# A graph block on one core: a reordered table stage, quarter pieces in the dense layers, token groups of 14 and 11, and the first layer's norm on ScalarE and GpSimd

## The chip, the core and the metric

The kernel runs on one core of a Trainium2 chip. The core has engines that run side by side, each working through its own queue in order: TensorE (PE, matrix products; PEld is its weight load), VectorE (DVE), ScalarE (ACT), GpSimd (POOL), and SyncE (SP), which issues most of the transfers. They wait for each other through semaphores. The metric is the device time of one execution in microseconds; lower is better.

## What is computed

A graph network (three layers), an attention block and a mixture of experts over 3125 nodes of 256 features, with 50,000 edges sorted by destination:

```python
xn = layernorm(x)
h = xn                                            # graph network, l = 0, 1, 2
    agg = segment_sum(h[src], dst, 3125)
    z = (1 + eps[l]) * h + agg
    m = relu(z @ W1[l] + b1[l]) @ W2[l] + b2[l]
    h = relu(layer_norm(m + h) * gamma[l] + beta[l])
x = x + h + mix(xn)                               # mix: attention and an MLP
t = layernorm(x)                                  # mixture of experts, top 2 of 8
    out = t + sum over chosen e of weight_e * (gelu(t @ w1[e] + b1[e]) @ w2[e] + b2[e])
x = x + out
```

## The kernel before

The nodes are 25 tiles of 125 rows. The engines' programs are written out by hand: each engine has a loop `for turn in range(TURNS)`, and in each turn it does its share for the tiles that are due. Queue order is the order of the calls inside a turn; `due(l, turn)` gives the tiles whose first product in layer `l` (`FIRST[l][t]`) falls in that turn.

**Start and mix.** Up to about 259 us: input norm, attention and MLP.

**Table stage** (turns 0 to about 34). A dense adjacency table (25 x 25 blocks of 125 x 125 edge counts, fp8) is built from the edge list. For each destination tile `j`, VectorE makes one-hot arrays (`sources`, `two_columns`, `four_columns`, `edge_places`, `ranks`, L1194 to L1241), TensorE ranks and permutes the edges (`rank` L719, `permute` L731), and then, in seven groups of up to four source tiles, VectorE compares (`places`, L1251), TensorE multiplies one-hot by one-hot (`count`, L740), and ScalarE stores the block (`evict`, L1686). `places(g)` needs two buffers back from `count(g - 2)`, `count(g)` needs two banks back from `evict(g - 2)`. Beside the groups, TensorE already sums the first layer's neighbours (`first_sums`, L757), VectorE adds them to the node (`first_add`, L1267), and the first layer's MLP runs for a tile: `mlp1` (L798), `relu1` on ScalarE, `mlp2` (L812), `pre_ln` on VectorE (row addition L1287 and the statistics L1291, L1292), the root of the variance on GpSimd (`ln_rs`, L1812 and L1813), `ln` on VectorE (two passes, L1298 and L1299), `relu2` on ScalarE (L1703, L1705), `h_T` (transposition, L824) and `z_next` (L1710), and on GpSimd `h_low` (L1889), the low half of the next layer's operand.

**Dense layers 1 and 2.** Neighbour sums are products of table and features (`dense`, L781): seven blocks of four tiles (the last has one) times two feature halves, each in two pieces of 13 and 12 source tiles. A turn holds one piece and, in most turns, one tile of the same MLP and norm. A piece waits until its source tiles are ready (`l_lo`). In layer 1 VectorE folds the table and checks it (`fold`, `judge`; TensorE transposes the verdict at L936). In layer 2 a finished tile becomes a token: `x2` (added to the mix and its statistics), GpSimd's `tok_rs`, `tok_n` (L1355), `tok_T` (L840), `tok_lg` (router product, L851).

**Routing and experts.** Tokens are routed in two groups of tiles, `TOKEN_GROUPS`. When a group's logits are there, VectorE chooses (`choose`, L1365 to L1377), TensorE counts positions (`token_ranks`, L861), VectorE places (`place`), GpSimd scatters the rows to memory (`scatter`, L1918, two for each tile, issued in the turn loop by `some_scatters`). The rows of each group are worked through in units of 128 rows, 64 in both groupings: load, `unit_T` (L876), `unit_1` (L886), gelu, `unit_2` (L897); VectorE copies each unit's weights (`unit_w`, L1428) and adds the second bias (`unit_y`, L1435). GpSimd, behind its last scatter, adds the tokens to the output rows (`tok_acc`, L1924, 25 passes), then gathers each tile's two results (`gather`, L1935); VectorE combines (`combine`), the first group between the second group's units, the second at the end.

The order that the change touches, VectorE's turn in the table stage:

```python
places(t0, 0)
for t in due(0, turn - 1):
    pre_ln(0, t)
edge_places(j - 1); places(t0, 1); rank_max(j - 1); places(t0, 2); ranks(j - 1)
for t in due(0, turn - 1):
    ln(0, t)
places(t0, 3); first_add(j - 7); places(t0, 4) ... places(t0, 6)
```

## Time and profile before

| | us |
|---|---|
| median of three runs | 1309.65 |
| lowest and highest run | 1303.31, 1311.4 |
| the profiled execution | 1310.96 |
| its span, first to last instruction | 1308.8 |
| TensorE busy | 1050.5 (80%) |
| VectorE busy | 683.9 (52%) |
| GpSimd busy | 420.7 (32%) |
| ScalarE busy | 349.2 (27%) |

The profile is one execution. A timeline row gives start, duration, engine, line, operation, tiles and count; in square brackets stands how long the engine had been idle and what released it. Durations of matrix products are modelled: products are pipelined, so one's end overlaps the next one's start by some tenths of a microsecond. Idle time of an engine that is not the bottleneck costs nothing.

### The profile page before, as it was taken

What the parts mean: (1) busy time and instruction counts of PE and PEld (TensorE: products, weight loads), DVE (VectorE), ACT (ScalarE), POOL (GpSimd) and SP (SyncE); (2) the same over time, 40 slices, a digit from 0 to 9 for tenths busy, and PEclk for the clock granted to TensorE, in tenths of its full rate; (3) what the DMA queues carried; (4) which work ended last, traced back from release to release, by engine and by line L of the source; (5) the groups of instructions that cost most, each with busy time, mean ns of one, the idle gap of its engine ahead of it and who ended that gap; (6) DMA issues with size and microseconds to landing.
All of it is one profiled execution on the core that took longest, in us unless ns stands there. A gap on an engine that the chain in (4) does not pass through costs nothing.

```text
span 1308.8 us, 20756 instructions
## 1 busy us (share of the span) xinstructions
PE 1050.5 (80%) x7252; PEld 796.8 (61%) x7252; DVE 683.9 (52%) x1603; ACT 349.2 (27%) x1052; POOL 420.7 (32%) x649
## 2 busy tenths in 40 slices
PE   2969999969877778787998999999987647969820
PEld 2738999848766666675454556555554546858720
DVE  2855332399788787642564333134554344545632
ACT  1403332234434334331111223011111112424410
POOL 2438554000010110111122233113333751686445
PEclk8858999959999999999999999999997768889965
DMA  4410110080000000011100000400000232635534
GB/s 131 131 46 3 13 41 21 24 274 1 2 2 1 1 2 1 1 56 45 29 1 1 1 1 2 125 1 1 2 1 7 71 115 65 173 108 164 149 117 110
DMA packets 71601, 66.59 MB, mean 51 GB/s; under 512 B 26498, under 2 KB 67806, under 8 KB 71319
## 3 DMA queue, kind: packets, MB, share of 16 engines
q1 hardware_dynamic: 58695, 52.30, 13.1%
q0 software_dynamic: 12800, 12.92, 3.9%
q8 instruction: 61, 1.00, 0.3%
q14 instruction: 45, 0.37, 0.1%
HBM read 40.70 MB, written 32.78 MB: 56 GB/s over the span
## 4 chain that ended last, share of the span: by engine, by line
PE 63%; DVE 14%; POOL 8%; issue 7%; DMA 4%; ACT 3%; SPq 1%; POOLq 0%; DVEq 0%
PE bank L781 19%; PE bank L757 7%; PE bank L812 5%; PE bank L697 5%; PE bank L705 5%; PE bank L798 4%; POOL xs_rows L1918 4%; PE bank L886 4%; PE bank L897 3%; DVE tokens L1251 3%; POOL arena L1935 2%; PE bank L740 2%; DVE tokens L1241 2%; PE bank L679 2%; DMA tokens<-in_x 1%
## 5 line engine op out<-in xcount | busy, mean ns | idle before, releaser
L1812 POOL TENSOR_SCALAR small<-small 125x1 f32<-125x1 f32 x150 | 40.3, 268 | 626.4 <-DVE small L1292 549.7
L757 PE MATMUL bank<-arena,HsA 125*128 125x250 fp8e4 (+1 forms) x1300 | 161.4, 269 | 3.7 <-DVE zT L1267 3.7
L781 PE MATMUL bank<-arena,HsA 125*128 125x500 fp8e4 (+1 forms) x700 | 140.4, 357 | 0.0
L781 PE MATMUL bank<-arena 125*128 125x500 fp8e4 (+1 forms) x700 | 138.9, 354 | 0.0
L1287 DVE TENSOR_TENSOR work<-bank,rows_area 125x256 f32<-125x256 f32 x75 | 31.8, 424 | 186.2 <-PE bank L812 181.3
L757 PEld LDWEIGHTS bank<-arena,HsA 125*128 125x128 f16 x1300 | 117.9, 99 | 15.0 <-issue 3.8
L1686 ACT ACTIVATE arena<-bank 125x500 fp8e4<-125x500 f32 (+1 forms) x175 | 91.6, 545 | 94.2 <-PE bank L740 93.8
L740 PE MATMUL bank<-tokens 128*128 128x125 f16 x625 | 67.8, 229 | 56.8 <-DVE tokens L1251 53.7
L1697 ACT ACTIVATE work<-bank,small 128x125 f32<-128x125 f32 x150 | 46.5, 361 | 228.0 <-PE bank L798 228.0
L781 PEld LDWEIGHTS bank<-arena,HsA 125*128 125x128 f16 x700 | 65.0, 100 | 67.3 <-issue 3.7
L781 PEld LDWEIGHTS bank<-arena 125*128 125x128 f16 x700 | 63.7, 97 | 66.4 <-issue 1.9
L1251 DVE TENSOR_TENSOR tokens<-tokens 128x1024 f16<-128x1024 f16 x150 | 100.6, 686 | 3.6 <-PE bank L740 3.4
L812 PE MATMUL bank<-work 128*125 128x256 f32 x300 | 85.4, 408 | 12.0 <-ACT work L1697 9.6
L1813 POOL TENSOR_TENSOR small<-small 125x1 f32<-125x1 f32 x150 | 89.7, 598 | 12.5
L740 PEld LDWEIGHTS bank<-tokens 128*128 128x128 f16 x625 | 43.9, 102 | 80.2 <-DVE tokens L1251 67.6
L886 PE MATMUL bank<-arena 128*128 128x128 f32 x512 | 75.8, 295 | 18.3 <-issue 11.9
L798 PEld LDWEIGHTS bank<-zT,work 128*128 128x128 f32 x600 | 80.4, 199 | 8.0 <-issue 3.8
L798 PE MATMUL bank<-zT,work 128*128 128x125 f32 x600 | 82.6, 282 | 3.2 <-ACT work L1697 3.2
L1935 POOL DMA_INDIRECT arena<-ys_rows,work x50 | 65.5, 1311 | 56.2 <-issue 36.5
L886 PEld LDWEIGHTS bank<-arena 128*128 128x128 f32 x512 | 68.9, 209 | 22.7 <-issue 14.1
L1918 POOL DMA_INDIRECT xs_rows<-tokens,work x50 | 65.6, 1313 | 38.4 <-issue 27.5
L697 PEld LDWEIGHTS bank<-arena 128*128 128x128 f32 x600 | 72.5, 195 | 1.6
(246 smaller groups left out, 1765.5 us busy)
## 6 DMA issues: line engine op xcount, KB each, us to landing
arena<-xs_rows SPq DMA_DIRECT2D x64, 128.0 KB, 3.0
ys_rows<-arena SPq DMA_DIRECT2D x64, 128.0 KB, 2.9
xs_rows<-in_x SPq DMA_DIRECT2D x2, 3125.0 KB, 20.0
arena<-in_L_ffn_w SPq DMA_DIRECT2D x16, 256.0 KB, 3.8
h_rows<-rows_area SPq DMA_DIRECT2D x5, 625.0 KB
acc_rows<-tokens SPq DMA_DIRECT2D x5, 625.0 KB
tokens<-acc_rows SPq DMA_DIRECT2D x5, 625.0 KB
out_x<-rows_area SPq DMA_DIRECT2D x25, 125.0 KB
```

What stands on the lines that cost most here:

```text
L697: i = mm(o, lhsT=fc1[:, k, m * 128:(m + 1) * 128], rhs=hmT[:, t % 2, k, :], start=(k == 0), stop=(k == KD - 1))
L740: i = mm(bank[2 + n % 2][:, tile_cols(ii)], lhsT=oh[:, n % 2, ii, :], rhs=oh[:, n % 2, 4 + ii, 0:P], start=True, stop=True)
L757: ins = mm(bank[4 + f][:, 0:w * P], lhsT=HsA[:, i, part, f * 128:(f + 1) * 128], rhs=table[:, at:at + w, i, :], start=(i == 0 and part == ...
L781: ins = mm(bank[b][:, 0:w * P], lhsT=hs_of(l)[:, i, part, f * 128:(f + 1) * 128], rhs=table[:, 4 * c:4 * c + w, i, :], start=(i == 0 and p ...
L798: i = mm(bank[6][:, tile_cols(m)], lhsT=W1[:, k, m * 128:(m + 1) * 128], rhs=zT[:, k, tile_cols(t)], start=(k == 0), stop=(k == KD - 1))
L812: i = mm(bank[7][0:P, 0:D], lhsT=tTs[:, n % 2, k, :], rhs=W2[:, k, :], start=(k == 0), stop=(k == KD - 1))
L886: i = mm(bank[1 + q % 2][:, m * 128:(m + 1) * 128], lhsT=wcur[:, q % 3, k * D + m * 128:k * D + (m + 1) * 128], rhs=xT[:, q % 2, k, :], st ...
L1251: v.tensor_tensor(oh[:, n % 2, :, :].rearrange("p c (n w) -> p c n w", w=2), pairs(Vd[:, j % 2, 8 * g:8 * g + 8, :], 64), in_pairs(iota1, ...
L1686: a.activation(table[:, j, 4 * g:4 * g + w, :].rearrange("p i d -> p (i d)"), bank[2 + n % 2][0:P, 0:w * P], ACT.Copy, scale=0.125, satura ...
L1813: return g.tensor_tensor(r, e, half[0:P, :], ALU.pow)
L1918: g.indirect_dma_start(out=xs_drams[n], out_offset=bass.IndirectOffsetOnAxis(ap=pos[:, k, t:t + 1], axis=0), in_=tok[:, t, :], in_offset=N ...
L1935: g.indirect_dma_start(out=yg[:, t % 4, k, :], out_offset=None, in_=ys_drams[n], in_offset=bass.IndirectOffsetOnAxis(ap=pos[:, k, t:t + 1] ...
```

## The change

- **Table stage, order.** TensorE's `mlp2` moves from the head of the turn behind group 2's sums, `h_T` from group 3 to group 5. On VectorE `first_add` moves up behind `places(t0, 0)`, `pre_ln` moves down behind `ranks`, `ln(0, t)` goes. On ScalarE `relu2` and `z_next` move behind the last eviction.
- **First layer's norm.** GpSimd computes the root and minus mean times root (`nb`), ScalarE scales and shifts (`normed`), GpSimd multiplies by gamma and adds beta (two passes over 125 x 256).
- **Quarter pieces.** Each dense piece is split in two (7, 6, 6 and 6 source tiles); a layer has 56 turns in place of 28, and after its first four tiles one tile in every second turn. Layer 1's first turn is 29 in place of 31. Units: one a turn in place of two.
- **Groups** of 14 and 11 tiles in place of 12 and 13 (35 and 29 units in place of 31 and 33). The first group's scatters come three a turn, one a turn in the last eight turns of layer 2, behind the bias additions of the turn.
- **Loads.** The eight loads of the second bias move behind the late experts' loads and get their own semaphore, for which `unit_y(0)` waits.
- `token_ranks` moves behind the turn's units.

```diff
-TOKEN_GROUPS = [12, 13]
+TOKEN_GROUPS = [14, 11]
...
-        DENSE = 4 * NC
-        AT = [0, NT + 6, NT + 6 + DENSE]
-        FIRST = [[t + 9 for t in range(NT)]] + [[AT[l] + t + 6 - (t >= 8) - (t >= 16) for t in range(NT)] for l in (1, 2)]
+        DENSE = 8 * NC
+        AT = [0, NT + 4, NT + 4 + DENSE]
+        FIRST = [[t + 9 for t in range(NT)]] + [[AT[l] + (12 + t if t < 4 else 8 + 2 * t) for t in range(NT)] for l in (1, 2)]
...
-        UNITS_A_TURN = 2
+        UNITS_A_TURN = 1
...
-        PIECES = [(0, 0, 0), (0, 1, 0), (1, 0, 0), (1, 1, 0), (0, 0, 1), (0, 1, 1), (1, 0, 1), (1, 1, 1)]
-        PIECES += [(c, f, a) for c in range(2, NC) for f in range(KD) for a in range(2)]
+        PIECES = [(c, f, a) for h in range(2) for c in range(2) for f in range(KD) for a in (2 * h, 2 * h + 1)]
+        PIECES += [(c, f, a) for c in range(2, NC) for f in range(KD) for a in range(4)]
...
             sp.wait_ge(d_mm, 2 * KD * NC)
-            for e in range(X):
-                sp.dma_start(b2all[:, X - 1 - e, :], e_b2[e:e + 1, :].broadcast_to([128, D])).then_inc(e_late, 16)
             for e in range(X - LATE, X):
                 load_expert(e, e_late)
+            for e in range(X):
+                sp.dma_start(b2all[:, X - 1 - e, :], e_b2_rows[e:e + 1, :].broadcast_to([128, D])).then_inc(e_b2, 16)
...
@@ TensorE, each turn
-                for t in due(0, turn - 1):
-                    mlp2(0, t)
                 for g in range(NG):
...
-                    if g == 3:
+                    if g == 2:
+                        for t in due(0, turn - 1):
+                            mlp2(0, t)
+                    if g == 5:
                         for t in due(0, turn - 2):
                             h_T(0, t)
...
@@ VectorE, each turn
                     places(t0, 0)
-                for t in due(0, turn - 1):
-                    pre_ln(0, t)
+                if 0 <= j - 7 < NT:
+                    first_add(j - 7)
...
                     ranks(j - 1)
                 for t in due(0, turn - 1):
-                    ln(0, t)
+                    pre_ln(0, t)
                 if 0 <= t0 < NT:
                     places(t0, 3)
-                if 0 <= j - 7 < NT:
-                    first_add(j - 7)
...
@@ ScalarE
+            def normed(t):
+                act.wait_ge(l_rs, t + 1)
+                a.activation(pre[:, t % 2, :], pre[:, t % 2, :], ACT.Identity, bias=nb[:, t % 2:t % 2 + 1],
+                             scale=rs[:, t:t + 1]).then_inc(l_xh, 1)
...
-                    if g == 2:
-                        for t in due(0, turn - 2):
-                            z_next(0, t)
                     if g == 4:
                         for t in due(0, turn - 1):
-                            relu2(0, t)
+                            normed(t)
+                for t in due(0, turn - 1):
+                    relu2(0, t)
+                for t in due(0, turn - 2):
+                    z_next(0, t)
...
@@ GpSimd
+            def ln_first(t):
+
+                s = t % 2
+                pool.wait_ge(l_mv, t + 1)
+                step(rsqrt(rs[:, t:t + 1], ve[:, t:t + 1], mv[:, t, 1:2]))
+                g.tensor_scalar(nb[:, s:s + 1], mv[:, t, 0:1], rs[:, t:t + 1], -1.0, ALU.mult, ALU.mult).then_inc(l_rs, 1)
+                pool.wait_ge(l_xh, t + 1)
+                step(g.tensor_tensor(pre[:, s, :], pre[:, s, :], gabc[:, :], ALU.mult))
+                g.tensor_tensor(pre[:, s, :], pre[:, s, :], bebc[:, :], ALU.add).then_inc(l_be, 1)
...
+            SHORT = AT[2] + DENSE - 8
...
-                some_scatters(2, turn)
                 for t in due(2, turn - 2):
                     tok_rs(t)
-                some_scatters(2, turn)
...
+                some_scatters(3 if turn < SHORT else 1, turn)
```

## Rows read from the trace of the kernel before

**Rows 1.** Windows; length; busy PE, PEld, DVE, ACT, POOL (instructions); granted clock, DMA, GB/s

```profile
396.90:410.60 13.70, 10.79 (x113) 8.84 (x111) 10.70 (x24) 5.33 (x16) 1.56 (x3) 1.00 0.01 1
...
988.00:1072.00 84.00, 49.45 (x292) 38.12 (x290) 33.54 (x98) 12.79 (x43) 53.01 (x65) 0.74 0.22 64
```

**Rows 2.** Timeline of TensorE, one turn of the table stage

```profile
462.21 0.40 PE L740 MATMUL bank<-tokens 128*128 128x125 f16 x4 [1.67 <-DVE tokens L1251]
...
468.50 1.13 PE L812 MATMUL bank<-work 128*125 128x256 f32 x4 [0.23 <-ACT work L1697]
...
469.47 0.39 PE L740 MATMUL bank<-tokens 128*128 128x125 f16 x4
...
472.05 0.40 PE L740 MATMUL bank<-tokens 128*128 128x125 f16 x4 [0.85 <-DVE tokens L1251]
...
473.45 0.81 PE L757 MATMUL bank<-arena,HsA 125*128 125x250 fp8e4 x6
...
475.93 0.40 PE L740 MATMUL bank<-tokens 128*128 128x125 f16 x4 [1.67 <-DVE tokens L1251]
```

**Rows 3.** Timeline of VectorE and GpSimd, the same turn

```profile
469.67 0.42 DVE L1287 TENSOR_TENSOR work<-bank,rows_area 125x256 f32<-125x256 f32 x1 [2.69 <-PE bank L812]
...
470.69 0.37 DVE L1232 TENSOR_TENSOR tokens<-arena,tokens 128x476 f16<-128x476 f16 x1
...
471.78 0.73 POOL L1889 TENSOR_TENSOR arena<-rows_area,arena 125x256 f16<-125x256 f32 x1
...
471.90 0.64 DVE L1226 TENSOR_TENSOR tokens<-tokens 128x17 f32<-128x17 f32 x1
...
474.27 0.48 DVE L1298 SCALAR_TENSOR_TENSOR work<-work,small 125x256 f32<-125x256 f32 x1
...
475.19 0.69 DVE L1251 TENSOR_TENSOR tokens<-tokens 128x1024 f16<-128x1024 f16 x1
```

**Rows 4.** Timeline of TensorE (one row VectorE), singled out from dense layers and units

```profile
597.01 4.55 PE L757 MATMUL bank<-arena,HsA 125*128 125x125 fp8e4 x50 [3.70 <-DVE zT L1267]
...
693.77 5.69 PE L781 MATMUL bank<-arena 125*128 125x500 fp8e4 x26
...
699.30 1.03 PE L812 MATMUL bank<-work 128*125 128x256 f32 x4
...
700.16 1.05 PE L798 MATMUL bank<-zT,work 128*128 128x125 f32 x8
...
703.05 0.49 DVE L1299 SCALAR_TENSOR_TENSOR work<-work,small 125x256 f32<-125x256 f32 x1
...
706.86 0.37 PE L936 MATMUL bank<-ident,small 128*1 128x128 f32 x1 [5.43 <-DVE small L1323]
...
801.76 1.51 PE L781 MATMUL bank<-arena 125*128 125x125 fp8e4 x24
...
984.37 0.34 PE L861 MATMUL bank<-work 125*125 125x96 f16 x1 [7.30 <-DVE work L1376]
...
1166.09 0.69 PE L876 MATMUL bank<-ident,arena 128*128 128x128 f32 x2 [7.03 <-DMA arena<-xs_rows]
```

**Rows 5.** Waits of TensorE, 641 to 1000; total us, times, longest

```profile
PE bank L798 <- ACT work L1697: 3.2, 4, 0.8
```

**Rows 6.** Groups by line; busy us, mean ns, idle before and its releasers

```profile
L1703 ACT ACTIVATE rows_area<-work 125x256 f32<-125x256 f32 x75 | 31.4, 420 | 78.4 <-DVE work L1299 78.4
...
L1918 POOL DMA_INDIRECT xs_rows<-tokens,work x50 | 65.6, 1313 | 38.4 <-issue 27.5 <-DVE work L1399 10.9
```

**Rows 7.** Timeline of GpSimd and VectorE, between the two unit groups

```profile
1161.31 15.99 POOL L1924 TENSOR_TENSOR rows_area<-rows_area,tokens 125x256 f32<-125x256 f32 x25
...
1171.36 6.50 DVE L1428 COPY arena<-arena 128x1026 f32 x1 [0.47 <-issue]
```

**Rows 8.** Timeline of GpSimd, first and last of 26 gathers at the end

```profile
1258.88 1.21 POOL L1935 DMA_INDIRECT arena<-ys_rows,work  x1 [24.02 <-issue]
...
1297.83 1.21 POOL L1935 DMA_INDIRECT arena<-ys_rows,work  x1 [0.30 <-issue]
```

## What I predict, and how the numbers come about

> **What bounds the kernel now.** I read the page first: TensorE 80% busy, VectorE 52%, and a chain that is mostly TensorE. An average over stages with different limits says little, so I cut the span into windows. In a turn of the table stage [rows 1] TensorE works 10.8 of 13.7 us, VectorE 10.7 and GpSimd 1.6: nobody is full, so two queues wait for each other in turn. Between 988 and 1072 us TensorE works 49 of 84 us at a granted clock of 0.74, while GpSimd works 53.
>
> The timeline shows the table's loop. TensorE multiplies a tile by W2 at 468.50 [rows 2]; VectorE adds the row, having waited 2.69 us for that product, and only behind it come the next compares [rows 3]; TensorE then waits 0.85 us for one compare and 1.67 us for another [rows 2]. The turn is a ring: group 3's count to the product (462.21 to 468.50), the product, VectorE's way to group 3's compare (469.67 to 475.88), and round again: 13.72 us (462.21 to 475.93).
>
> The two dense layers are TensorE's own work with few waits [rows 4, 5]. Behind them GpSimd's scatters set the pace, then the units, whose weight copies GpSimd can hold up [rows 7], and the end is a row of gathers, 1258.88 to 1297.83 [rows 8].
>
> **The table turn.** TensorE's new order is ranks and groups 0 to 2, the product, groups 3 to 6, W1. VectorE's new order puts the row addition behind the long permutation compare and ahead of group 3's compare, and its two norm passes go (474.27 to 475.19, 0.92 us). So the product no longer opens a turn that VectorE must wait out, but behind it TensorE still has to wait for the addition and one compare. The new ring in four pieces:
> - group 3's count to the point where the next turn's group 0 can begin: 462.21 to 468.50 less the 0.23 wait, 6.06 us (the transposition, W1 and permutation are in it in either order);
> - groups 0 to 2 with the ranks: 469.47 to 474.26 less the 0.85 wait, 3.94, less about 0.16 of modelled overlap at its end, 3.78;
> - the product, 1.13;
> - product's end (469.63) to VectorE's next instruction behind addition and statistics (470.69), 1.06, then a compare of 0.69 and the hand-over of 0.05 (475.88 to 475.93): 1.80.
>
> Sum 12.77, say 12.7: 1.0 us less than 13.72. Eighteen turns (10 to 27) hold both a product and counts; the last lack the ranks and shrink a little further. **Term: -19.** VectorE itself has 10.7 - 0.9 = 9.8 us of work and fits.
>
> GpSimd now does the norm's two full passes, ScalarE one. No row shows them on GpSimd in this place; the nearest is its subtraction on the same 125 x 256 elements, 0.73 us [rows 3]. ScalarE's pass is like its ReLU on as many elements, 0.42 us [rows 6]. Three GpSimd passes are 2.2 us of a 12.7 us turn, and ScalarE's turn grows from 5.3 to about 5.8 us. Two waits are new. ScalarE waits for GpSimd's root behind the fifth eviction; behind it are queued two evictions, which TensorE's counts want only two groups on. GpSimd waits for ScalarE's pass; behind it is queued only the last tile's subtraction, wanted layers later. The tile itself is transposed a turn on, so the norm's latency is covered by that turn. Without the cover it returns, as at the hand-over below.
>
> The cost that worries me is in one row: the 17-element maximum took 0.64 us (471.90) while GpSimd's subtraction ran (471.78 to 472.51), and behind it VectorE went on at once. VectorE stood still until GpSimd was through, for most of it. Lower bound for the two new passes: nothing, where VectorE has slack. Upper bound: 0.73 each for all three, on the path, 2.2 us a turn. I take nothing, nearer the lower: the passes fall some 3 us behind the addition, in VectorE's first compares of the next turn, and there it is about a microsecond ahead of TensorE. Bounds of the term: -19 to +20.
>
> The Trainium skill ("SBUF — State Buffer", Who interferes with whom) says that a VectorE instruction with two SBUF inputs and a GpSimd instruction that reads SBUF take one port pair as an exclusive lock, and the later blocks fully. The rows above agree for this pair; by that rule applied to every pass on the path, the turn would be near 14.9 us, which is the first rival.
>
> **The hand-over to layer 1.** TensorE waits 3.70 us (597.01, [rows 4]) for the sum's addition, which stood last in VectorE's turn; it now stands ahead of the row addition, so this goes. Against it, the last four turns carry a quarter piece in place of a half, 2.6 us less to hide the longer norm behind (VectorE's 0.92 us became three passes on two engines). **Term: -1**, bounds -4 to +5.
>
> **Quarter pieces.** A half piece is 5.69 us (26 products, 693.77, [rows 4]), so a quarter is 2.6 or 3.1; the products are the same ones. What changes is the room behind each product before its tile is wanted again. A tile takes from its product's end (700.33) to the norm's end (703.54) 3.2 us, plus ScalarE's 0.42 [rows 6]: 3.7 with hand-overs. Layer 1 asks for it after one quarter and one W1 (1.05, 700.16): 3.5 to 4.1 us, a wait of 0.2 on average, 15 tiles: +3. With the narrow last block a quarter is half of 1.51 (801.76), the room 1.7, the wait 2 us, four tiles: +8. Layer 2 asks for its tile two quarters later; it fits. Against that, turns with two tiles go (3.2 us of waits in four places, [rows 5], and as much in smaller ones), and the table check (5.43 us, 706.86) starts behind a turn without a tile, about 3 less. **Term: +2**, bounds -6 to +25 (0.6 more per tile of both layers).
>
> **Choice, scatters, first unit.** Before, TensorE stops for the choice at 977.1 (984.37 less 7.30, [rows 4]), and the first unit comes at 1072, where the window of [rows 1] ends: 95 us. After: 21 us to the first scatter (the wait, ranks of 14 tiles, two quarters, one tile to its norm). Then 21 scatters at 1.86 (65.6 + 27.5 over 50, [rows 6]) with four tiles' other GpSimd steps (an estimate of 2.3 a tile: two roots and a bias addition, each near the 0.73 of [rows 3]): 48. Then the last tiles, each a serial pass through product and norm (4.2, 699.30 to 703.54) and the token's norm, which is much the same again, 8.4, times four and a half: 37. That is 106, 11 us longer, but from a point two half pieces and one tile earlier (11.4 + 2 us less done before it). On SP's queue the eight loads of the second bias now stand behind the late experts' and still ahead of the first unit's load; that queue starts at the last dense product, one such tile pass of 8.4 us ahead of the first unit, so its cost lies between nothing and a few us. **Term: -2**, bounds -12 to +10.
>
> **Units and tail.** Before, the second group's scatters end late and TensorE waits 7.03 us (1166.09, [rows 4]); meanwhile GpSimd's 25 accumulations (15.99 us, 1161.31, [rows 7]) hold VectorE's weight copy: begun at 1171.36, it takes 6.50 us and ends 0.56 us behind the last of them (1177.30). After, the second group has 22 scatters, not 26, and the first four more units, so that wait goes; but the 16 us of accumulations now fall into running units, and each needs a copy. I expect 15 us of stop where there were 13, and some 4 gained because five units, not ten, precede the second choice. **Term: -2**, bounds -16 to +4. The second bias's own semaphore costs nothing: its first reader stands two units behind the reader that waited before, and behind that only the same units' work is queued. Tail: 22 gathers, not 26, at 1.56 (38.95 over 25, [rows 8]): **-6**.
>
> **Sum.** -19 - 1 + 2 - 2 - 2 - 6 = -28. The span of 1308.8 becomes 1281; the profiled execution adds 2.2 (1310.96), and stands 1.3 above the median of 1309.65, so the median comes to about 1282.
>
> **Rivals.**
> - *GpSimd's passes stand on VectorE's path.* For it: 0.64 us at 471.90 and 6.50 us at 1171.36. Against: VectorE has 2.9 us to spare in the new turn (12.7 less 9.8). Three passes at 0.73 on the path make 14.9 us a turn, 18 x 2.2 = 40 us more: 1322, slower than before. It decides from 1.5 us of blocking a turn (28 / 18). Chance 0.08; partly so (1 us, 1300) 0.12.
> - *Half the depth, twice the waits.* With two quarters between tiles the serial pass sets both layers' pace: 0.6 us for each of 42 tiles, +25: 1305. For it: room and chain are within 0.3 us of each other. Against: the wide pieces are long enough by the rows. Chance 0.13.
> - *The accumulations don't stop the units,* because copies get in between: 13 us less, 1269. For it: VectorE got between GpSimd's passes in the table turn. Against: nine in a row (5.9 us at 15.99 / 25) did not let the copy of 1171.36 through. Chance 0.17.
>
> The forecast holds 0.50, with 1272 to 1292 as its own range. The range 1262 to 1306 takes in the third rival, the partial first and the second. About 1% is what a measurement of this kernel can tell from no change (1296.5 to 1322.8): forecast and third rival, with half of the partial cases, give faster 0.73; the first rival stands at the upper bound, 0.06 of its 0.08 beyond it, so slower 0.06; the rest, same, 0.21.
>
> **What would show it.** Right: table turns near 12.7 us, in which TensorE's one long wait, about 1.8 us, stands before group 3's count; GpSimd's two passes near 0.7 us; waits of 2 us at transpositions in layer 1's narrow block; no wait for scatters between unit groups, but one weight copy of 10 us or more; 22 gathers at the end. Wrong: compares stretched well over 0.69 us; waits at every tile of the layers; the first unit after more than 115 us from the choice.

## The result, and the profile after

The changed kernel takes 1261.24 us (median of 4 runs, 1252.78 to 1264.33) against 1306.48 us before (median of 4): a ratio of 0.9643 with a 95% interval of 0.9578 to 0.9708. The forecast was 1282 and its range ended at 1262: right in direction, too small in size, 21 us off. The profiled execution took 1259.05 us, its span is 1257.2 us (before: 1310.96 and 1308.8).

Five moments of the two traces tell where the difference arises. The first four are starts on TensorE's timeline, in us; the forecast is the sum of the prediction's terms up to that moment.

| moment | before | changed | difference | forecast |
|---|---|---|---|---|
| product of the first layer's last tile | 633.78 | 595.68 | -38.1 | -20 |
| product of layer 1's last tile | 826.52 | 797.62 | -28.9 | |
| first unit's transposition | 1072.32 | 1047.56 | -24.8 | -20 |
| last unit's transposition | 1248.07 | 1202.91 | -45.2 | -22 |
| end of the span | 1308.8 | 1257.2 | -51.6 | -28 |

So the table stage gave nearly twice its term, the layers took some of that back, the units gave 20 us where 2 were expected, and the end gave its 6.

First a table turn. The windows view of the changed kernel (columns as in [rows 1]), over one turn:

```profile
430.17:442.07 11.90, 10.13 (x113) 8.87 (x112) 9.85 (x21) 5.90 (x17) 4.43 (x6) 1.00 0.01 1
```

The turn is 11.90 us where it was 13.70; VectorE lost 0.85 us of work, GpSimd took on 2.87. TensorE's timeline of the changed kernel, one turn (answers to [rows 2]):

```profile
442.07 1.03 PE L814 MATMUL bank<-work 128*125 128x256 f32 x4
444.88 0.40 PE L742 MATMUL bank<-tokens 128*128 128x125 f16 x4 [1.78 <-DVE tokens L1254]
...
450.46 0.39 PE L742 MATMUL bank<-tokens 128*128 128x125 f16 x4
...
453.98 1.03 PE L814 MATMUL bank<-work 128*125 128x256 f32 x4
```

The waits of 0.85 and 1.67 us are gone; one wait of 1.78 us stands ahead of group 3's count. VectorE and GpSimd in that turn (answers to [rows 3]):

```profile
443.14 0.42 DVE L1290 TENSOR_TENSOR work<-bank,rows_area 125x256 f32<-125x256 f32 x1 [1.60 <-PE bank L814]
...
444.16 1.86 DVE L1254 TENSOR_TENSOR tokens<-tokens 128x1024 f16<-128x1024 f16 x3
...
448.75 1.13 DVE L1254 TENSOR_TENSOR tokens<-tokens 128x1024 f16<-128x1024 f16 x1
...
447.56 0.90 POOL L1905 TENSOR_TENSOR work<-work 125x256 f32<-125x256 f32 x1 [1.35 <-ACT work L1707]
448.54 0.79 POOL L1906 TENSOR_TENSOR work<-work 125x256 f32<-125x256 f32 x1
449.29 1.12 POOL L1912 TENSOR_TENSOR arena<-rows_area,arena 125x256 f16<-125x256 f32 x1
```

VectorE waits 1.60 us for the product and reaches group 3's compare at 444.16. GpSimd's passes take 0.90 and 0.79 us, and the next turn's first compare, beside them, 1.13 us where 0.69 is usual; but TensorE's count at 450.46 waits for nothing. Next TensorE, singled out from the hand-over, layer 1's narrow block and the choice (answers to [rows 4]), and ScalarE at the hand-over:

```profile
604.06 0.65 PE L826 MATMUL bank<-ident,rows_area 125*128 125x125 f32 x2 [3.62 <-ACT zT L1720]
...
769.43 0.45 PE L826 MATMUL bank<-ident,rows_area 125*128 125x125 f32 x2 [1.99 <-ACT rows_area L1713]
...
770.93 2.02 PE L814 MATMUL bank<-work 128*125 128x256 f32 x4
776.66 0.43 PE L826 MATMUL bank<-ident,rows_area 125*128 125x125 f32 x2 [1.95 <-ACT rows_area L1713]
...
783.35 1.98 PE L814 MATMUL bank<-work 128*125 128x256 f32 x4
...
949.55 0.35 PE L863 MATMUL bank<-work 125*125 125x112 f16 x1 [7.14 <-DVE work L1379]
...
602.92 0.42 ACT L1713 ACTIVATE rows_area<-work 125x256 f32<-125x256 f32 x1 [2.19 <-POOL work L1906]
...
603.55 0.36 ACT L1720 ACTIVATE zT<-bank 128x250 f32<-128x250 f32 x1
```

At the hand-over the old wait of 3.70 us is gone and one of 3.62 appears four turns later: TensorE wants the copy of the last tile but one (603.55), which stands in ScalarE's queue behind a ReLU that waits for GpSimd's pass. The narrow block shows the waits of 2 us that were forecast, and something that was not: from 769.7 to 773.1 us, right behind the first of them, and again from 783.4 to 786.8 the granted clock is 0.50, the lower of its two levels, and the product by W2 takes 2.02 and 1.98 us where it takes 1.03 at 1.00 (453.98). Last, the accumulations and the gathers (answers to [rows 7] and [rows 8]):

```profile
1115.10 20.15 POOL L1947 TENSOR_TENSOR rows_area<-rows_area,tokens 125x256 f32<-125x256 f32 x25
...
1118.84 1.54 DVE L1431 COPY arena<-arena 128x1026 f32 x1 [0.47 <-issue]
...
1129.75 1.92 DVE L1431 COPY arena<-arena 128x1026 f32 x1 [0.46 <-issue]
...
1247.33 1.22 POOL L1958 DMA_INDIRECT arena<-ys_rows,work  x1 [0.31 <-issue]
```

The 25 accumulations fall among running units, as forecast, but take 20.15 us where they took 15.99, and the longest of the nine copies beside them is 1.92 us. No copy of 10 us, and no stop. The windows view of the unit stage, before and changed, from the first unit's transposition to the last one's:

```profile
1072.32:1248.07 175.75, 145.21 (x909) 128.74 (x909) 93.77 (x182) 64.06 (x192) 86.43 (x78) 0.89 0.45 129
...
1047.56:1202.91 155.35, 139.46 (x899) 122.75 (x898) 94.54 (x190) 64.03 (x191) 91.03 (x80) 0.93 0.52 144
```

Of the 20.4 us, 5.8 are TensorE's own work (145.21 against 139.46, at a mean granted clock of 0.89 and 0.93). Part of that is the stop between the groups: before, the granted clock was at 0.50 from 1164.1 to 1170.9 and again from 1177.7 to 1181.1 us, at the stop's two waits. So a stop cost more than the time waited.

### The profile page after: what moved, and what is told of

The parts are those of the page before. It is cut to its first block, busy times and chain, and to the rows that moved or that the text cites. A ratio compares the mean times of both kernels' runs of the same rounds, so it can differ in the third digit from the quotient of the medians.

```text
span 1257.2 us, 20782 instructions
## 1 busy us (share of the span) xinstructions
PE 1041.6 (83%) x7252; PEld 792.2 (63%) x7252; DVE 660.3 (53%) x1553; ACT 360.0 (29%) x1077; POOL 482.6 (38%) x724
## 4 chain that ended last, share of the span: by engine, by line
PE 65%; DVE 15%; POOL 8%; issue 5%; DMA 3%; ACT 2%; SPq 1%; POOLq 0%; DVEq 0%
PE bank L783 14%; PE bank L759 10%; PE bank L699 5%; PE bank L814 5%; PE bank L707 5%; PE bank L888 5%; PE bank L899 4%; PE bank L800 3%; PE bank L742 3%; POOL small L1824 2%; POOL xs_rows L1941 2%; DVE tokens L1254 2%; DVE work L1290 2%; DVE small L1294 2%; PE bank L681 2%
## 5 line engine op out<-in xcount | busy, mean ns | idle before, releaser
L1823 POOL TENSOR_SCALAR small<-small 125x1 f32<-125x1 f32 x150 | 43.6, 291 | 507.2 <-DVE small L1295 393.9
L783 PE MATMUL bank<-arena 125*128 125x500 fp8e4 (+1 forms) x700 | 148.0, 364 | 0.0
L783 PE MATMUL bank<-arena,HsA 125*128 125x500 fp8e4 (+1 forms) x700 | 147.3, 365 | 0.0
L1691 ACT ACTIVATE arena<-bank 125x500 fp8e4<-125x500 f32 (+1 forms) x175 | 94.9, 546 | 121.0 <-PE bank L742 120.8
L783 PEld LDWEIGHTS bank<-arena 125*128 125x128 f16 x700 | 66.6, 100 | 67.7 <-issue 7.5
L1254 DVE TENSOR_TENSOR tokens<-tokens 128x1024 f16<-128x1024 f16 x150 | 104.3, 721 | 3.3 <-PE bank L742 3.1
L1713 ACT ACTIVATE rows_area<-work 125x256 f32<-125x256 f32 x75 | 31.3, 417 | 253.6 <-DVE work L1302 230.3
L1824 POOL TENSOR_TENSOR small<-small 125x1 f32<-125x1 f32 x150 | 94.3, 629 | 12.5
L888 PEld LDWEIGHTS bank<-arena 128*128 128x128 f32 x512 | 65.3, 200 | 17.7 <-ACT arena L1740 9.6
L699 PEld LDWEIGHTS bank<-arena 128*128 128x128 f32 x600 | 72.2, 195 | 1.6
```

The lines of the kernel that those rows point to most:

```text
L699: i = mm(o, lhsT=fc1[:, k, m * 128:(m + 1) * 128], rhs=hmT[:, t % 2, k, :], start=(k == 0), stop=(k == KD - 1))
L783: ins = mm(bank[b][:, 0:w * P], lhsT=hs_of(l)[:, i, part, f * 128:(f + 1) * 128], rhs=table[:, 4 * c:4 * c + w, i, :], start=(i == 0 and p ...
L888: i = mm(bank[1 + q % 2][:, m * 128:(m + 1) * 128], lhsT=wcur[:, q % 3, k * D + m * 128:k * D + (m + 1) * 128], rhs=xT[:, q % 2, k, :], st ...
L1254: v.tensor_tensor(oh[:, n % 2, :, :].rearrange("p c (n w) -> p c n w", w=2), pairs(Vd[:, j % 2, 8 * g:8 * g + 8, :], 64), in_pairs(iota1, ...
L1691: a.activation(table[:, j, 4 * g:4 * g + w, :].rearrange("p i d -> p (i d)"), bank[2 + n % 2][0:P, 0:w * P], ACT.Copy, scale=0.125, satura ...
L1824: return g.tensor_tensor(r, e, half[0:P, :], ALU.pow)
```

## The experiments

All thirteen are set beside the kernel before, run on the same chip. This table puts their profiles side by side: the distance between the products of successive tiles in the table stage, then starts as above, in us.

| kernel | table turn | first layer's last product | first unit | last unit | span |
|---|---|---|---|---|---|
| before | 13.70 | 633.8 | 1072.3 | 1248.1 | 1308.8 |
| changed | 11.90 | 595.7 | 1047.6 | 1202.9 | 1257.2 |
| old_table_order | 12.32 | 606.2 | 1056.0 | 1210.5 | 1264.9 |
| norm_on_vectore | 11.94 | 593.8 | 1040.9 | 1199.6 | 1253.7 |
| half_pieces | 11.90 | 595.2 | 1048.5 | 1208.1 | 1262.4 |
| groups_12_13 | 11.91 | 596.5 | 1051.3 | 1209.0 | 1267.7 |
| before_groups_14_11 | 13.70 | 633.3 | 1085.1 | 1247.3 | 1301.4 |
| before_sums_spread | 13.70 | 632.9 | 1071.3 | 1243.0 | 1303.1 |
| before_again | 13.70 | 633.5 | 1072.1 | 1246.5 | 1305.2 |
| three_first | 10.81 | 577.2 | 1029.8 | 1185.9 | 1239.6 |
| norm_three_narrow | 11.52 | 584.0 | 1027.6 | 1184.8 | 1238.4 |
| late_tiles_on_vectore | 10.81 | 573.1 | 1016.9 | 1174.6 | 1227.4 |
| passes_twice | 12.5 | 614.2 | 1070.9 | 1228.6 | 1282.3 |
| idle_before_copy | 11.90 | 597.2 | 1051.4 | 1215.3 | 1269.1 |
| idle_before_row | 11.90 | 597.5 | 1051.1 | 1228.5 | 1283.5 |

The last two rows run the changed kernel's code up to the units, and their first unit comes 3.6 and 3.8 us later than its own. Where two rows differ by no more than that in the last three columns, one profile each does not tell them apart.

**Parts undone, one at a time: old_table_order.** TensorE, VectorE and ScalarE follow the old order in the table stage; the norm stays where the change put it.

```diff
+                for t in due(0, turn - 1):
+                    mlp2(0, t)
...
-                    if g == 2:
-                        for t in due(0, turn - 1):
-                            mlp2(0, t)
...
```

> The changed kernel with the order of the table stage as before on TensorE, VectorE and ScalarE; the first layer's norm stays with ScalarE and GpSimd. Ring theory: the old ring of 13.72 us a turn loses only the norm's 0.92 us on VectorE's way to group 3's compare: 12.8 us, against 11.90 with the new order; over 18 turns 16 us more than the changed kernel: about 1277 us. Rival 1, VectorE's load sets the turn and the norm's move did it all: turns of 11.9 us in the old order too, 1261 us. Rival 2, the order did it all: turns of 13.7 us, 18 by 1.8 = 32 us more, about 1293 us.

Measured: 1268.19 us, ratio 0.9737 (0.9663 to 0.9811), turns of 12.32 us: between the ring's 12.8 and the rival's 11.9. The missing half microsecond is in VectorE's timeline of this kernel, behind the product:

```profile
443.03 0.42 DVE L1289 TENSOR_TENSOR work<-bank,rows_area 125x256 f32<-125x256 f32 x1 [2.10 <-PE bank L814]
...
445.26 0.17 DVE L1228 TENSOR_TENSOR tokens<-tokens 128x17 f32<-128x17 f32 x1
...
447.15 0.69 DVE L1253 TENSOR_TENSOR tokens<-tokens 128x1024 f16<-128x1024 f16 x1
```

From the addition to group 3's compare it is 4.12 us here and was 5.52 before (469.67 to 475.19, [rows 3]). Of the 1.40 us between them 0.92 is the norm, and 0.47 is the 17-element maximum, 0.17 us here against the 0.64 that it took beside GpSimd's subtraction. So the stretched row in [rows 3] stood on the ring of before and was part of what could be won. The Trainium skill ("SBUF — State Buffer", Who interferes with whom) gives the rule for it: of a VectorE instruction with two inputs in SBUF, the core's working memory, and a GpSimd instruction that reads SBUF, the later waits until the other is through. The rows agree: the maximum ended at 472.54, 0.03 us behind the pass (472.51).

**norm_on_vectore.** The two norm passes go back to VectorE, behind the turn's last compare; the new order stays.

```diff
@@ VectorE
+                for t in due(0, turn - 1):
+                    ln(0, t)
...
@@ ScalarE
-                    if g == 4:
-                        for t in due(0, turn - 1):
-                            normed(t)
...
@@ GpSimd
-                    ln_first(t)
+                    ln_rs(0, t)
```

> The changed kernel with the first layer's two norm passes on VectorE again, put last in VectorE's turn of the table stage, behind the last compare; the new order stays. Ring theory: the turn is set by TensorE's product, VectorE's row addition and the compare behind it, and VectorE, at 9.85 of 11.90 us, has room for 0.92 us at the end of its turn, ahead of compares that it does about a microsecond early: turns of 11.9 to 12.3 us, 1261 to 1268 us. Rival 1, VectorE's load sets the turn: 0.92 us more for each of 18 turns, 17 us: 1278 us. Rival 2, GpSimd's two passes cost VectorE more than they save (they stretch one compare of each turn from 0.69 to 1.13 us): the turn falls below 11.9 and the time below 1261 us.

Measured: 1253.15 us, ratio 0.9586 (0.9523 to 0.9649); the intervals of this and of the changed kernel overlap. The turn is 11.94 us, as the ring says, so in this order the norm's move gives 0.04 us a turn. What it costs is at the hand-over: the last four distances between products, up to layer 1's first, sum to 48.0 us here and to 57.1 in the changed kernel. TensorE's timeline here has the wait at the last transposition at 1.11 us:

```profile
599.97 0.40 PE L826 MATMUL bank<-ident,rows_area 125*128 125x125 f32 x2 [1.11 <-ACT zT L1722]
```

The windows view over those four distances, here and in the changed kernel, shows what the 9.1 us are:

```profile
573.89:621.93 48.04, 41.84 (x208) 22.12 (x209) 25.56 (x44) 6.76 (x21) 8.56 (x15) 1.00 0.08 20
...
571.44:628.58 57.14, 45.84 (x209) 23.47 (x210) 20.62 (x36) 9.00 (x25) 18.14 (x27) 0.91 0.06 16
```

TensorE waits 5.1 us longer in the changed kernel, and its own work takes 4.0 us longer at a granted clock of 0.91 in place of 1.00. The whole span is 3.5 us shorter here (1253.7 against 1257.2). Rival 2's sign, then, but not its reason: the turn did not fall below 11.9.

**half_pieces.** Layers 1 and 2 in the half pieces and turns of before, with the places of scatters, table check and units that go with them.

```diff
-        DENSE = 8 * NC
+        DENSE = 4 * NC
...
-        FIRST = [...] + [[AT[l] + (12 + t if t < 4 else 8 + 2 * t) for t in range(NT)] for l in (1, 2)]
+        FIRST = [...] + [[AT[l] + t + 6 - (t >= 8) - (t >= 16) for t in range(NT)] for l in (1, 2)]
```

> The changed kernel with the half pieces of before in layers 1 and 2, their turns, and the places of scatters, table check and units by those turns; the new table stage and the groups of 14 and 11 stay. In the changed kernel layer 1 gives back some 16 us against before (its lead falls from 37 us at its 6th tile to 21 at its end), of which 8 to 12 in the narrow last block, where each tile waits 2 us at its transposition. Theory A, quarter pieces cost more than they give: 10 to 15 us less than the changed kernel, 1246 to 1251 us. Theory B, they pay behind the choice, where one tile no longer follows two half pieces and four scatters: 5 to 10 us more, 1266 to 1271 us. The prediction's own figure was a cost of 2 us: 1259 us.

Measured: 1264.65 us, ratio 0.9674 (0.9637 to 0.9711), 3.4 us above the changed kernel's median with intervals that overlap, and neither theory by itself. Layer 1's last product comes at 789.36, so quarter pieces cost 8.3 us there (797.62; 801.3 and 801.7 in the two idle_ kernels, whose code is the same up to there). Then they give it back: from there to the first unit it is 259.2 us with halves and 249.9 with quarters. The row of the choice in this kernel shows where: TensorE stops for it at 956.4 (962.80 less 6.36), 14 us later than in the changed kernel (942.4), although layer 1 ended 8 us earlier; from the choice to the first unit halves then take 92 us and quarters 105.

```profile
962.80 0.35 PE L863 MATMUL bank<-work 125*125 125x112 f16 x1 [6.36 <-DVE work L1379]
```

**groups_12_13.**

```diff
-TOKEN_GROUPS = [14, 11]
+TOKEN_GROUPS = [12, 13]
```

> The changed kernel with groups of 12 and 13 tiles again, all else as changed. In the changed kernel the units stage took 161 us from the first unit's transposition to the last unit, against 181 before, though the prediction gave it 2 us less. Theory A, the gain does not come from the groups: with 26 scatters behind the second choice the last one is issued some 6.6 us later (4 by 1.65 us, from 1115 to about 1122), still ahead of the 32nd unit at about 1130, so no wait appears; only the end gets four gathers longer (4 by 1.6): 1261 + 6.5 = about 1268 us. Theory B, the groups of 14 and 11 are what took the stops away: TensorE waits again for the second group's rows (7 us before) and one weight copy is held behind the accumulations (5.8 us before): 1268 + 13 = about 1281 us.

Measured: 1277.13 us, ratio 0.9797 (0.973 to 0.9863), the median of four executions from 1269.45, the profiled one, to 1290.11. (The expectation counts the unit stage to the end of the last unit; the table counts to its start, 155 us and 176 before.) In the profile no stop comes back: the largest distance between units behind the first eight is 3.5 us, and the last scatter is issued at 1123.3, while the first group's units still run. First unit, units and end cost 3.7, 2.4 and 4.4 us more. The 4.4 at the end are the four gathers of theory A; the first two are no larger than the differences between profiles of equal code, and 3.0 of the 3.7 are there by layer 1's end (800.6), where the groups have no part yet. That is theory A's picture, and 10 us of the profile. The median is 8 us above the profiled execution (4.5 without the longest, 1290.11), and what those are stays open.

**before_groups_14_11.** The same edit the other way round, on the kernel before.

> The kernel before with groups of 14 and 11 tiles alone. Theory A, the groups are what took away the stop between the two groups' units: the 7 us wait for the second group's rows goes (four more units ahead of it, four scatters fewer), the weight copies fall among running units and none is held for 6.5 us (5.8 us), and the end has four gathers less (6.5 us): 1309 - 19 = about 1290 us. Theory B, the stop went because the second choice comes earlier with one unit to a turn: the groups alone give the gathers at most, and the first choice, now two tiles later, costs some of it back: 1303 to 1309 us.

Measured: 1302.63 us, ratio 0.9962 (0.992 to 1.0003): theory B's time, by neither theory's road. The stop between the groups does go: the unit stage (first to last unit) falls from 175.75 to 162.2 us. But the first choice, two tiles later, puts the first unit 12.8 us back, and the two cancel. What is left is the end, 54.0 us behind the last unit in place of 60.7. So the groups alone take the stop away, and by groups_12_13 the rest of the change takes it away without them; which part of the rest does so was not run.

**before_sums_spread.** On the kernel before, the accumulations stand two and two behind the gathers.

```diff
             for t in range(NT):
-                tok_acc(t)
-            for t in range(NT):
                 gather(t)
+                for a in range(2 * t, min(2 * t + 2, NT)):
+                    tok_acc(a)
```

> The kernel before with GpSimd's 25 accumulations taken from their row of 16 us and put two and two behind the gathers of the first group's tiles; all else as before. Port theory: the weight copy that took 6.50 us was held because the passes followed each other without a gap; with no more than two in a row no copy takes more than about 2 us, and the stop loses 4 to 5.8 us: about 1304 us, and the first gathers come some 5 us earlier. Rival, the copy was held by something else at that place (the first two units behind a stop of TensorE): it takes 6 us or more again, 1309 us.

Measured: 1305.46 us against 1309.41, ratio 0.9959 (0.994 to 0.9977). No copy takes longer than 1.21 us, the first gather comes 7.4 us earlier (1174.1, 1181.5 before), and the unit stage loses 4.0 us against before (2.7 against before_again). The port theory's figure.

**before_again.** The kernel before, unchanged, for one row.

> The kernel before once more, for one row: the weight copy that took 6.50 us beside the 25 accumulations. In seven other traces about 65 such copies fell beside accumulations, and the longest took 2.40 us. Theory A, the long copy belongs to this kernel's timing (VectorE idle, GpSimd's passes evenly spaced at 0.64 us when the copy comes): again 6 us or more. Theory B, it was one unlucky meeting: below 2.5 us, and the units stage about 5 us shorter. Time 1309 or 1304 us.

GpSimd and VectorE in this trace:

```profile
1158.63 16.01 POOL L1924 TENSOR_TENSOR rows_area<-rows_area,tokens 125x256 f32<-125x256 f32 x25
...
1157.57 0.70 DVE L1428 COPY arena<-arena 128x1026 f32 x1 [0.49 <-issue]
...
1168.39 6.81 DVE L1428 COPY arena<-arena 128x1026 f32 x1 [0.47 <-issue]
```

6.81 us (1307.34 us in all): the held copy belongs to this kernel. VectorE's last work ahead of the row ends at 1158.27, the row begins at 1158.63, and 25 passes take 16.01 us, 0.64 each.

**idle_before_copy.** The changed kernel with one wait more, at unit 24's copy.

```diff
+                if q == 24:
+                    dve.wait_ge(t_acc, 10)
```

> The changed kernel with one wait added: VectorE's copy for unit 24, which comes some 3 us ahead of GpSimd's 25 accumulations, waits until ten of them are done, so that VectorE is idle when the row of passes begins and its copy meets passes that follow each other evenly, as in the kernel before (copies of 6.50 and 6.81 us in its two traces, each to the end of the row). Theory A, a row that begins while VectorE is idle runs at 0.64 us a pass and does not let the copy in: the copy begins at about the tenth pass, 6.4 us into the row, and ends with it, some 10 us long; with the wait, TensorE loses about 18 us: about 1279 us. Theory B, the copy gets in after two or three passes, as all copies in the changed kernel do (up to 2.45 us): a copy below 2.5 us, and only the added wait is lost, 8 us: about 1269 us. Then what held the copy in the kernel before stays open.

```profile
1117.10 18.17 POOL L1949 TENSOR_TENSOR rows_area<-rows_area,tokens 125x256 f32<-125x256 f32 x25
...
1119.95 0.43 DVE L1442 TENSOR_TENSOR arena<-bank,arena 128x256 f32<-128x256 f32 x1 [0.56 <-PE bank L899]
1125.18 2.30 DVE L1433 COPY arena<-arena 128x1026 f32 x1 [4.81 <-POOL rows_area L1949]
```

Measured: 1270.84 us and a copy of 2.30 us: theory B. But the wait came too late for its purpose: VectorE still worked until 1120.38, 3.3 us into the row (18.17 us long, not 16).

**idle_before_row.** The same wait at unit 20's copy.

> As the run before, but the wait stands at unit 20's copy, which comes some 5 us ahead of the row of 25 accumulations, and is again for ten of them: now VectorE does nothing from before the first pass until the copy, as in the kernel before. Theory A, a row that begins with VectorE idle does not let the copy in: it begins some 6.4 us into the row and ends with it, 8 us long or more, and about 20 us are lost to the added wait and the copy: 1281 us. Theory B, the copy gets in within 2.5 us, as in the last run (2.30 us): 12 us lost, about 1273 us, and what held the copy in the kernel before stays open.

```profile
1117.25 15.99 POOL L1949 TENSOR_TENSOR rows_area<-rows_area,tokens 125x256 f32<-125x256 f32 x25
...
1108.95 0.42 DVE L1442 TENSOR_TENSOR arena<-bank,arena 128x256 f32<-128x256 f32 x1
1124.54 9.26 DVE L1433 COPY arena<-arena 128x1026 f32 x1 [15.16 <-POOL rows_area L1949]
...
1133.90 2.05 PE L888 MATMUL bank<-arena 128*128 128x128 f32 x8 [22.54 <-issue]
```

Measured: 1285.22 us. Theory A: the copy begins 7.3 us into the row and ends at 1133.80, 0.56 us behind the row's last pass, as it did before. TensorE stands still for 22.54 us.

**The ring itself: three_first.** One compare moved ahead of the addition on VectorE.

```diff
+                if 0 <= t0 < NT:
+                    places(t0, 3)
                 for t in due(0, turn - 1):
                     pre_ln(0, t)
-                if 0 <= t0 < NT:
-                    places(t0, 3)
```

> The changed kernel with one line moved: on VectorE group 3's compare goes ahead of the row addition instead of behind it. Ring theory: TensorE's one long wait of a table turn, 1.78 us ahead of group 3's count, is there because the addition waits for the product; with the compare ahead of it, group 3's count follows the product at once, and group 4's compare comes behind the addition, about 0.5 us late: turns of 10.6 to 10.8 us in place of 11.90, over 18 turns 20 us less: about 1240 us. Rival 1, TensorE's own work, 10.13 us and the gaps between its instructions, already sets most of the turn: 11.5 us and about 1254 us. Rival 2, another wait takes the place (the addition is now late, and with it the norm and the transposition of the same tile): turns of 11.9 us, 1261 us.

Measured: 1240.74 us, ratio 0.9465 (0.9443 to 0.9486), turns of 10.81. TensorE in this kernel, and VectorE's two steps:

```profile
444.21 1.03 PE L814 MATMUL bank<-work 128*125 128x256 f32 x4
445.08 0.39 PE L742 MATMUL bank<-tokens 128*128 128x125 f16 x4
...
447.02 0.40 PE L742 MATMUL bank<-tokens 128*128 128x125 f16 x4 [0.69 <-DVE tokens L1254]
...
443.73 0.68 DVE L1254 TENSOR_TENSOR tokens<-tokens 128x1024 f16<-128x1024 f16 x1
445.28 0.42 DVE L1290 TENSOR_TENSOR work<-bank,rows_area 125x256 f32<-125x256 f32 x1 [0.87 <-PE bank L814]
```

Group 3's count follows the product at once, and of the 1.78 us a wait of 0.69 ahead of group 4 is left. The ring theory had 10.6 to 10.8 us and 1240.

**passes_twice.** Each of GpSimd's two passes is done twice, so gamma and beta enter the first layer twice.

```diff
+                step(g.tensor_tensor(pre[:, s, :], pre[:, s, :], gabc[:, :], ALU.mult))
+                step(g.tensor_tensor(pre[:, s, :], pre[:, s, :], bebc[:, :], ALU.add))
```

> The changed kernel with each of GpSimd's two norm passes of the first layer done twice (the output is then not the reference's): 1.7 us more of GpSimd's work in each table turn. Ring theory: GpSimd is at 4.4 of 11.90 us and stands on no one's path there: turns of 11.9 to 12.0 us, and only the hand-over to layer 1, where a tile's norm is waited for, grows by 1.7 us a tile for four or five tiles: 1261 + 8 = about 1269 us. Rival, the passes stand on VectorE's path: up to 1.7 us more in each of 18 turns, 30 us: turns of 13.6 us, 1291 us.

Measured: 1284.53 us and turns of about 12.5: neither. ScalarE and TensorE in one turn:

```profile
445.58 0.42 ACT L1713 ACTIVATE rows_area<-work 125x256 f32<-125x256 f32 x1 [2.79 <-POOL work L1908]
...
447.74 1.18 ACT L1691 ACTIVATE arena<-bank 125x500 fp8e4<-125x500 f32 x2
...
447.92 0.39 PE L742 MATMUL bank<-tokens 128*128 128x125 f16 x4 [0.50 <-ACT arena L1691]
```

The longer passes reach TensorE, but not through VectorE: the ReLU waits 2.79 us for them, the next turn's evictions are queued behind it on ScalarE, and a count waits 0.50 us for an eviction. Some 0.6 us a turn arrive of the 1.7 added; the rest is the slack that the real change has there. The hand-over, where the passes have no cover, grows as well (64.3 us for the last four distances against 57.1).

**norm_three_narrow** and **late_tiles_on_vectore** put edits together. Both have group 3's compare ahead of the addition, as in three_first, and move layer 1's last five tiles out of the narrow block's turns; the first has the whole norm on VectorE, the second only that of tiles 18 to 24.

```diff
-        ... 8 + 2 * t ...
+        ... 8 + 2 * t if l == 2 or t < 20 else {20: 50, 21: 54, 22: 56, 23: 58, 24: 60}[t] ...
...
@@ late_tiles_on_vectore alone, ScalarE
-                            normed(t)
+                            if t < 18:
+                                normed(t)
...
```

> The changed kernel with three edits: the norm's two passes on VectorE, last in its turn; group 3's compare ahead of the row addition; and the last five tiles of layer 1 moved from the narrow block's pieces to turns 50, 54, 56, 58 and 60, most of them the wide pieces of layer 2. By the ring theory the three add up: 1253 us for the norm, 20 us less for the compare (VectorE's 10.8 us of work is then the bound of the turn, so perhaps 16), and 6 us less for the narrow block, where three waits of 2 us and the gaps about them go: 1227 to 1235 us. Rival 1, with the compare moved VectorE is full, and its norm passes stand in the ring: 1245 us. Rival 2, the late tiles of layer 1 are missed by the pieces that need all 25 tiles (the 10th of layer 2), and the narrow block's gain is lost there: 1235 to 1241 us.

Measured: 1240.68 us, ratio 0.9472 (0.9451 to 0.9494), turns of 11.52: rival 1, the norm is in the ring now. VectorE of this kernel waits 0.26 us for GpSimd's root and then spends 1.3 us on the passes:

```profile
444.35 0.82 DVE L1301 SCALAR_TENSOR_TENSOR work<-work,small 125x256 f32<-125x256 f32 x1 [0.26 <-POOL small L1823]
445.20 0.48 DVE L1302 SCALAR_TENSOR_TENSOR work<-work,small 125x256 f32<-125x256 f32 x1
```

> The changed kernel with group 3's compare ahead of the row addition, with the last five tiles of layer 1 moved out of the narrow block's pieces, and with the norm of tiles 18 to 24 of the first layer on VectorE (the tiles whose turns hold no counts any more); tiles 0 to 17 keep it on ScalarE and GpSimd. Theory: GpSimd's and ScalarE's passes are worth having while VectorE has compares to do (10.81 us a turn against 11.52 with the norm on VectorE) and cost about 9 us where TensorE waits for a tile to come through (the last four products and the way to layer 1 took 48.0 us with the norm on VectorE, 57.1 without): 1240.7 - 9 - 4 (narrow block) = about 1228 us, with turns of 10.81. Rival, the last tiles are held by ScalarE's order (the next layer's copy stands behind the ReLU) and not by the passes: 1237 us.

Measured: 1229.47 us (1229.18 to 1245.08), ratio 0.946 (0.9368 to 0.9553), the fastest median of all. Turns of 10.81; the last four distances are 47.7 us (56.1 in three_first); from layer 1's first product to layer 2's it is 201.0 us (206.0). The sum of the parts held.

## Why the prediction was right in direction and too small in size

Two terms failed by 18 us each in the same direction: the table stage with its hand-over gave 38.1 us where 20 were forecast, the units 20.4 where 2 were. A third failed by 13 us against them, the way from the first layer's end to the first unit. That the total missed by 21 us and not by more is luck: the third error hid part of the other two.

**The table turn.** The mechanism was right: three_first, derived from it, came out within a microsecond. The term was mis-sized in two ways. First, the ring's pieces were too long, 12.77 us where 11.90 were measured. From group 3's count to the next group 0 it is 5.58 us (444.88 to 450.46), not 6.06; from there to the product 3.52 (450.46 to 453.98), not 3.78; from the product to the count 2.81, not 2.93. I had added rows to their ends and subtracted the printed waits. But an end is modelled and lies some 0.16 us behind the point where the next instruction can start, and a wait is counted from it, so each wait costs 0.16 more than printed; and a wait of 0.16 for an eviction, 0.32 by starts, was left in. A sum from start to start over the same rows of before, each wait taken out with its 0.16, comes to 12.13 (5.58, 3.62 and 2.93) and is 0.2 long instead of 0.9. Second, the last turns. The first fourteen distances gave 24 us where 14 were forecast, the last ten another 16, where "shrink a little further" and the hand-over's 1 us gave 6: the turn that had held the 3.70 us wait fell from 14.07 to 8.82, while the one ahead of it rose from 8.33 to 10.42. Against both, the first product itself comes 2.6 us later (335.15, 332.52 before), now that it stands behind group 2.

**The norm.** Costing it at nothing in steady turns was right: GpSimd's passes stretch a compare that TensorE doesn't wait for. The two orders of the compare and the old order, with the norm on either side, show when the move pays:

| order | norm on VectorE | norm on ScalarE and GpSimd |
|---|---|---|
| old | 13.70 | 12.32 |
| as changed | 11.94 | 11.90 |
| compare ahead of the addition | 11.52 | 10.81 |

It pays where VectorE's row of instructions is in the ring, and in the changed order it isn't. (In the old order the norm stood between product and compare; whether leaving it on VectorE at the turn's end would have paid as well there was not run.) At the hand-over I took -1 with bounds to +5; the passes cost 9 us there against norm_on_vectore, 4 of them by the clock. Against the kernel before, whose turns there hold half pieces, the last four distances are level (57.0 and 57.1 us).

**Quarter pieces and the way to the first unit.** Four waits of 2 us were forecast in the narrow block and three of 1.95 to 1.99 and one of 1.36 came. Choice to first unit was 106 us by the forecast and is 105 (942.4 to 1047.6). The two terms together were nothing; measured is +13.3 from the first layer's last product to the first unit, of which 9.2 come by layer 1's last product (201.9 us, 192.7 before). The step that failed is the price of a wait: the waits were counted, but not that the clock falls at them. Of the 9.2 us, 4.8 are TensorE's own work (186.1 us busy at a mean granted clock of 0.96, 181.3 at 0.99 before). Quarter pieces alone measure +8.3 up to layer 1's last product and -9.2 behind it (half_pieces against changed), the groups about +13 behind it (half_pieces and before_groups_14_11, each against before): 13 less 9.2 are the other 4.

**The units.** Here the step that failed is "each needs a copy; I expect 15 us of stop where there were 13". The stop's going was worth 14 to 16 us (from first to last unit 162.2 us in before_groups_14_11 and 159.6 in half_pieces, 175.75 before); the eight kernels with quarter pieces and one unit to a turn, whose units run to the end without an added wait, take 154.6 to 158.8; and no new stop came. The third rival's condition was the true one. I had read one row of 6.50 us as how copies and accumulations meet. In the three rows in which a copy was held, VectorE had been idle since before the first pass (idle_before_row brings this about in the changed kernel); in none of the rows that began among running units was one held.

**The end.** 22 gathers: 54.3 us behind the last unit's transposition in place of 60.7, as forecast.

## What to carry to other kernels

Where two in-order queues wait for each other, work out the turn from start to start around the ring, and look which single instruction, moved by one place, takes the wait away: one compare was worth 18 us of the table stage (three_first, 595.7 to 577.2). Moving work to an idle engine pays only while the relieved engine is in the ring, and it costs latency at the ends of the loop, where nothing covers it, and the clock that TensorE loses there on top; the best version here splits the work by tile for that reason. A lone extreme row in a trace is a fact about its circumstances; before it carries a term, ask what the engine was doing when it began.

## What the runs showed of the hardware

A row of GpSimd instructions back to back can hold a VectorE copy to its end. Three rows began while VectorE was idle (before, before_again, idle_before_row): they ran evenly, 15.99 to 16.01 us for 25 passes, and the copy that came into them took 6.50, 6.81 and 9.26 us, each to half a microsecond behind the last pass. In the kernel before, VectorE's first work in the row is an addition that took its usual 0.42 us, just ahead of the held copy:

```profile
1170.47 0.42 DVE L1435 TENSOR_TENSOR arena<-bank,arena 128x256 f32<-128x256 f32 x1 [9.53 <-PE bank L897]
```

In the rows that began among VectorE's work, 18 to 20.5 us long, about a hundred copies in eleven traces took 0.69 to 2.45 us. Why VectorE's work at the row's beginning opens it for later copies, even after 4.81 us of idleness (idle_before_copy), stays open.

Waits of TensorE of 2 to 4 us can cost clock. In the changed kernel the granted clock fell to 0.50, the lower of its two levels, for 3.4 us behind a wait of 2.40 us (587.46) and behind two of the waits of 2 us in layer 1's narrow block, and for 6.8 us at the wait of 3.62. Not every such wait did this: behind the second one of the narrow block, 1.95 us, it stayed at 1.00.
